# Two layers of a graph network: loads moved to ScalarE's queue, second sets of buffers, index copies between softplus halves

### What is the reference?

```python
# layer 0 (GIN)
agg = segment_sum(edge_weight[:, None] * x[src], dst)
h = relu((x + agg) @ W1 + b1) @ W2 + b2
x = layernorm(x + h)
# layer 1 (SchNet); messages go from dst to src
h1 = x @ lin1_w.T
c = 0.5 * (cos(edge_weight * pi / 10) + 1)
f = softplus(edge_attr @ nn_w1.T + nn_b1) - log(2)          # edge_attr: 50 per edge
W = (softplus(f @ nn_w2.T + nn_b2) - log(2)) * c[:, None]
agg = segment_sum(W * h1[dst], src)
x = layernorm(x + (h1 + agg) @ lin2_w.T + lin2_b)
```

### What was edited?

In the first edge stage the load of `attr` moves from SP to ScalarE, and ScalarE's order within a tile changes: the copy for the second half of this tile, the first softplus half, the copy for the first half of the next tile, the load of `attr`, the second softplus half. In the second edge stage `hid`, `dstb`, `ohT` and `h1w` have two sets with semaphores of their own (`hid` lies in the space of `wgt`), `hid` is loaded by ScalarE one tile ahead, and SP no longer waits for landed scatters (`written`) before it loads blocks; BEHIND, the number of tiles by which the sums start later, is 6 in place of 4.

```diff
-BEHIND = 4
+BEHIND = 6
...
                         for k in range(TABLES):
                             with sp.Fori(k * TABLE_TILES, min((k + 1) * TABLE_TILES, T)) as t:
-                                wait_apart(sp, z1_set, made(t, 1), passed_sp)
-                                sp.dma_start(attr[0:GAUSS + 1, :, :].rearrange("a h e -> a (h e)"), attr_cols[:, ds(t * TE, TE)]).then_inc(attr_in, 16)
                                 store_hidden(t)
...
+                        def load_attributes(t):
+
+                            act.wait_ge(z1_set, made(t, 1))
+                            act.dma_start(attr[0:GAUSS + 1, :, :].rearrange("a h e -> a (h e)"), attr_cols[:, ds(t * TE, TE)]).then_inc(attr_in, 16)
+
...
+                        def copy_indices(t, h):
+
+                            for s in range(HALF * h, HALF * h + HALF):
+                                act.wait_ge(gathered[s], 16 * (jobs.number() + 1))
+                            nc.scalar.activation(gidx[h][:, :], srci[:, ds(t * SUB + HALF * h, HALF)],
+                                                 ACT.Copy).then_inc(gidx_ready[h], 1)
+
+                        copy_indices(0, 0)
+                        act.wait_ge(attr_padded, 1)
                         with act.Fori(0, T) as t:
-                            windows = jobs.windows()
-                            with act.Fori(0, windows):
-                                j = jobs.number()
-                                jobs.read_ahead(t)
-                                for h in range(2):
-                                    for s in range(HALF * h, HALF * h + HALF):
-                                        act.wait_ge(gathered[s], 16 * (j + 1))
-                                    nc.scalar.activation(gidx[h][:, :], srci[:, ds(t * SUB + HALF * h, HALF)],
-                                                         ACT.Copy).then_inc(gidx_ready[h], 1)
+                            copy_indices(t, 1)
+                            with act.Fori(0, jobs.windows()):
                                 jobs.step()
-                            for h in range(2):
-                                soft_1(t, h)
+                            jobs.read_ahead(t)
+                            soft_1(t, 0)
+                            copy_indices(t + 1, 0)
+                            load_attributes(t)
+                            soft_1(t, 1)
...
+def freed_in_set(n, h):
+
+    return 2 * n + h + CREDIT - 1
...
-    hid = sbuf("e_hid", [P, 2, HE], f32)
+    hid = [wgt[:, TE * b:TE * b + TE].rearrange("p (h e) -> p h e", h=2) for b in range(2)]
...
-    dstb, ohT = sbuf("dstb", [P, TE], i16), sbuf("ohT", [P, TE], bf16)
-    h1w = sbuf("h1w", [P, D], bf16)
+    dstb, ohT = ([sbuf(f"{n}{b}", [P, TE], dt) for b in range(2)] for n, dt in (("dstb", i16), ("ohT", bf16)))
+    h1w = [sbuf(f"h1w{b}", [P, D], bf16) for b in range(2)]
...
-                    wait_apart(sp, oh_set, j + 1, passed_sp)
-                    sp.dma_start(dstb[:, :], dst16[ds(t, 1), :].broadcast_to([P, TE])).then_inc(dstb_in, 16)
-                    wait_apart(sp, taken, freed(j, 1), passed_sp)
-                    sp.dma_start(h1w[0:KEEP, :], h1_parts[ds(node, WIN), :].rearrange("r (k d) -> k r d", k=3)).then_inc(h1w_in, 16)
+                    wait_apart(sp, oh_set[b], n + 1, passed_sp)
+                    sp.dma_start(dstb[b][:, :], dst16[ds(t, 1), :].broadcast_to([P, TE])).then_inc(dstb_in[b], 16)
+                    wait_apart(sp, taken[b], freed_in_set(n, 1), passed_sp)
+                    sp.dma_start(h1w[b][0:KEEP, :], h1_parts[ds(node, WIN), :].rearrange("r (k d) -> k r d", k=3)).then_inc(h1w_in[b], 16)
...
             def tile_beside_sums(c, k, table):
                 t = c * 2 + (alone + k)
-                load_hidden(t)
                 load_windows(t, (alone + k) % 2)
                 find_blocks(*following(c, k))
-                written()
                 load_blocks(*following(c, k), table)
...
+            def load_hidden(t, b):
+
+                act.dma_start(hid[b][:, :, :], hid_d[ds(t + 1, 1), :, :, :].rearrange("o h p e -> p (o h) e")).then_inc(hid_in[b], 16)
+
+            def windows_of(t, b, n):
+                load_hidden(t + 1, 1 - b)
                 windows = jobs.windows()
```

More of the change, by code:

```diff
@@ L73, in edge_network_kernel @@
         nwin_d = nc.dram_tensor("nwin_d", [NGRP * P, 1], i32, kind="Internal").ap()
-        hid_d = nc.dram_tensor("hidden", [T + 1, 2, P, HE], f32, kind="Internal").ap()
+        hid_d = nc.dram_tensor("hidden", [T + 2, 2, P, HE], f32, kind="Internal").ap()
         x1_d = nc.dram_tensor("x1_d", [NPAD, D], f32, kind="Internal").ap()
@@ L78, in edge_network_kernel @@
         sorted_d = [nc.dram_tensor(f"sorted_messages{k}", [TABROWS + TE, RW], f32, kind="Internal").ap() for k in range(TABLES)]
-        srci = sb("srci", [P, T * SUB], i32)
+        srci = sb("srci", [P, (T + 1) * SUB], i32)
         dstf = sb("dstf", [P, T * SUB], f32)
@@ L171, in _ @@
                 def _(act):
-                    act.dma_start(srci[:, :], src_cols).then_inc(src_cols_in, 16)
+                    act.dma_start(srci[:, 0:COLS], src_cols).then_inc(src_cols_in, 16)
                     for i, v in enumerate((b2, nnb2, lin2b)):
@@ L251, in _ @@
                     dve.memset(slot_node[:, PARTS * SLOTS:], NPAD)
+                    dve.memset(srci[:, T * SUB:], 0)
                     dve.memset(slot_row[:, PARTS * SLOTS:], 0)
@@ L282, in _ @@
                     dve.wait_ge(src_cols_in, 16)
-                    dve.tensor_single_scalar(bucket_i, srci[:, :], 7, ALU.arith_shift_right).then_inc(parted, 1)
-                    dve.tensor_single_scalar(place_i, srci[:, :], P - 1, ALU.bitwise_and).then_inc(parted, 1)
+                    dve.tensor_single_scalar(bucket_i, srci[:, 0:COLS], 7, ALU.arith_shift_right).then_inc(parted, 1)
+                    dve.tensor_single_scalar(place_i, srci[:, 0:COLS], P - 1, ALU.bitwise_and).then_inc(parted, 1)
                     dve.wait_ge(w_in, 16)
@@ L367, in _ @@
                         prime(sp, spare[16:17, :], hid_st, zero)
-                        sp.wait_ge(attr_padded, 1)
                         end = sp.alloc_register("sp0_end")
@@ L379, in _ @@
                         store_hidden(T)
+                        sp.dma_start(hid_d[T + 1, :, :, :].rearrange("h p e -> p h e"), hid[:, :, :]).then_inc(hid_st, 16)
                         for q in range(PARTS):
@@ L385, in _ @@
                                          zero[:, :].rearrange("p (o e) -> p o e", o=1).broadcast_to([P, 2, 4 * RW])).then_inc(blocks_cleared, 16)
-                        sp.wait_ge(hid_st, 16 * (T + 2))
+                        sp.wait_ge(hid_st, 16 * (T + 3))
                         sp.wait_ge(blocks_cleared, 16 * (T + PARTS))
@@ L431, in _ @@
                                     if s % HALF == 0:
-                                        pool.wait_ge(gidx_ready[s // HALF], j + 1)
+                                        pool.wait_ge(gidx_ready[s // HALF], t + 1)
                                     wait_apart(pool, summed, SUB * j + s + 1, passed)
@@ L612, in edge_network_kernel @@
                          h1_parts, sorted_d, dstf, rank, meta, cols, basef, base, nwin, pidx, spare_rows,
-                         ones3, landed, bias3, w_sb["nn2T"], bank, aggT, slot_node, slot_row, tail)
+                         ones3, landed, bias3, w_sb["nn2T"], wgt, bank, aggT, slot_node, slot_row, tail)
         with ExitStack() as c6:
@@ L694, in in_pairs @@
         with engine.Fori(first, first + 1) as t:
-            tile(t, 1)
+            tile(t, 1, first // 2)
     even = first + first % 2
@@ L698, in in_pairs @@
         for b in range(2):
-            tile(c * 2 + (even + b), b)
+            tile(c * 2 + (even + b), b, c + even // 2)
     if past_last % 2:
         with engine.Fori(past_last - 1, past_last) as t:
-            tile(t, 0)
+            tile(t, 0, past_last // 2)
 def count_bucket(dve, counts, bucket16, cols, hits, q, b):
@@ L988, in layer1_edges @@
 def layer1_edges(nc, sem, sbuf, dst16, hid_d, h1_parts, sorted_d, dstf, rank, meta, cols, basef, base, nwin,
-                 pidx, spare_rows, ones3, landed, bias3, nn2T, bank, aggT, slot_node, slot_row, tail):
+                 pidx, spare_rows, ones3, landed, bias3, nn2T, wgt, bank, aggT, slot_node, slot_row, tail):
     f32, i32, i16, bf16 = mybir.dt.float32, mybir.dt.int32, mybir.dt.int16, mybir.dt.bfloat16
     ALU, ACT, ds = mybir.AluOpType, mybir.ActivationFunctionType, bass.ds
-    hid = sbuf("e_hid", [P, 2, HE], f32)
+    hid = [wgt[:, TE * b:TE * b + TE].rearrange("p (h e) -> p h e", h=2) for b in range(2)]
     soft2 = [sbuf(f"soft2_{h}", [P, HE], f32) for h in range(2)]
@@ L1008, in layer1_edges @@
     sums = [bank[0], bank[1], bank[6]]
[L1010 to L1013, removed]
+    hid_in, dstb_in, h1w_in, oh_set, taken = ([sem(f"{n}{b}") for b in range(2)]
```

(83 more changed lines are left out.)

### What did one profiled run look like?

How to read it: one execution, slowest core, us unless ns; L and a number is a source line. 1 busy time by engine, 2 the same in 40 slices (tenths; PEclk the granted TensorE clock), 3 DMA queues, 4 the chain that set the end, 5 groups by cost and what they waited for, 6 DMA issues and landing times. The chain is left out here.

```text
span 9318.6 us, 216512 instructions
## 1 busy us (share of the span) xinstructions
PE 6492.3 (70%) x38816; PEld 4761.7 (51%) x38817; DVE 6475.0 (69%) x20428; ACT 3467.2 (37%) x6781; POOL 6293.7 (68%) x6541
## 2 busy tenths in 40 slices
PE   2767666776777777676666667777777777777676
PEld 1444444444444444444444446666666666666665
DVE  7777777777777766666655556777777777777555
ACT  2333333333333333333544443333333333333202
POOL 2777777777777777775277777777777777777400
PEclk9787887777777777777876778989888889888887
DMA  3444444444444444444444446666666666666554
GB/s 100 147 148 149 146 144 148 146 147 143 149 146 145 149 144 146 146 147 142 146 134 132 135 133 199 211 206 206 208 208 206 205 206 208 210 206 206 175 160 147
DMA packets 803242, 1533.31 MB, mean 165 GB/s; under 512 B 193070, under 2 KB 206820, under 8 KB 802707
## 3 DMA queue, kind: packets, MB, share of 16 engines
q1 hardware_dynamic: 593415, 1093.58, 37.1%
q0 software_dynamic: 209456, 436.16, 16.0%
q10 hardware_dynamic: 348, 3.33, 0.1%
HBM read 967.92 MB, written 564.58 MB: 164 GB/s over the span
## 5 line engine op out<-in xcount | busy, mean ns | idle before, releaser
L1232 POOL DMA_INDIRECT sorted_messages<-rows,sidx x3224 | 3207.7, 995 | 1153.7 <-issue 926.6
L434 POOL DMA_INDIRECT xg<-x_rows,gidx x3224 | 3044.2, 944 | 1307.9 <-issue 1017.6
L477 PE MATMUL bank<-onehot,xg 128*128 128x42 f32 x6448 | 988.2, 304 | 1233.3 <-DMA xg<-x_rows,gidx 1222.8
L477 PEld LDWEIGHTS bank<-onehot,xg 128*128 128x128 f32 x6448 | 886.1, 210 | 1298.8 <-DMA xg<-x_rows,gidx 1285.6
L1158 PE MATMUL bank<-hot,block_rows 128*128 128x128 f32 x9312 | 1432.6, 325 | 146.0 <-DVE hot L1314 145.8
L1158 PEld LDWEIGHTS bank<-hot,block_rows 128*128 128x128 f32 x9312 | 1383.0, 239 | 177.2 <-issue 153.7
L483 PE MATMUL bank<-attr,nn 128*128 128x512 f32 x1612 | 1427.4, 1039 | 3.4 <-DVE hid L509 2.4
L631 PE MATMUL bank<-bias_b,ones 128*128 128x512 bf16 x3627 | 1116.3, 443 | 0.0
L1128 PEld LDWEIGHTS bank<-w_nn2T,e_hid 128*128 128x128 f32 x6448 | 914.2, 206 | 133.4 <-DMA e_hid<-hidden 61.4
L1285 DVE SCALAR_TENSOR_TENSOR rows<-filt,meta,bank 128x128 f32<-128x128 f32 x3224 | 905.2, 343 | 97.5 <-DVE filt L1276 45.2
L1139 PE MATMUL bank<-h1w,ohT 128*128 128x128 bf16 x3224 | 318.1, 258 | 901.9 <-DVE ohT L1261 901.3
(11 more groups left out here) (182 smaller groups left out, 8148.3 us busy)
## 6 DMA issues: line engine op xcount, KB each, us to landing
block_rows<-sorted_messages SPq DMA_DIRECT2D x389, 792.0 KB
hidden<-hid SPq DMA_DIRECT2D x404, 512.0 KB
e_hid<-hidden SPq DMA_DIRECT2D x403, 512.0 KB
sorted_messages<-zero SPq DMA_DIRECT2D x403, 264.0 KB
dstb<-dst SPq DMA_DIRECT2D x403, 256.0 KB
attr<-attr_cols SPq DMA_DIRECT2D x403, 204.0 KB
xg<-x_rows,gidx POOLq DMA_INDIRECT x3224, 4.4
sorted_messages<-rows,sidx POOLq DMA_INDIRECT x3224
```

Source lines behind the costliest of these rows:

```text
L434: pool.indirect_dma_start(xg[s][:, :], None, x_rows, bass.IndirectOffsetOnAxis(ap=gidx[s // HALF][:, s % HALF:s % HALF + 1], axis=0),).the ...
L477: nc.tensor.matmul(bank[0][:, 0:WIN], xg[s][:, :], onehot[:, s, :], start=(s == 0), stop=(s == SUB - 1)).then_inc(summed, 1)
L1232: pool.indirect_dma_start(table, bass.IndirectOffsetOnAxis(ap=sidx[b][h][:, s:s + 1], axis=0), rows[b][h][:, s, :], None).then_inc(landed[ ...
```

### How fast was the old version?

| | |
|---|---|
| median of 3 runs | 9329.31 us (9318.74 to 9339.53) |
| profiled execution, and its span | 9320.27 us, 9318.6 us |
| busy: PE, DVE, ACT, POOL | 70%, 69%, 37%, 68% |
| gathers `xg`, L434, POOL | 3224, 3044.2 us busy |
| scatters `sorted_messages`, L1232, POOL | 3224, 3207.7 us busy |
| loads of `block_rows` (one a turn, one to spare) | 389 |
| of these turns, beside tiles (SUMMING) | 298 |
| POOL's wait between the last scatter and the nodes' stage | 453.8 us |

### What was expected?

The prediction took GpSimd's issue of indirect transfers to bound both edge layers. It summed 9329 - 125 (copies) + 10 (tail) = 9214 us, put at 9230 us because some waits may be late landings, range 9145 to 9320 us.

### Faster or slower?

Slower: a run takes 0.80% more time than it did.

The changed kernel is slower: 9401.39 us (median of 9 runs, 9375.06 to 9417.31) against 9325.2 us of the kernel before (10 runs); the ratio is 1.0080, 95% interval 1.0069 to 1.0091. I had forecast 9230 us.

A forecast was written before the change was run, and what follows sets the result against it.

The forecast's parts named there:

- GpSimd sets the pace of both edge stages: Both edge layers: they go at the pace of GpSimd, which issues eight indirect transfers for each of 403 tiles.
- The 194 us of waiting that I counted: First edge layer: gathers start 1.307 us apart, back to back 1.247 us; 3223 x 0.060 = 194 us of waiting.
- Nothing to win in the second edge stage: Second edge layer: two buffer sets and loads from another queue shorten only waits GpSimd does not share; no gain expected.
- The tail grows by two turns, +10 us: Tail: two tiles fewer are summed beside the scatters, so two more turns at 5.0 us each, +10 us.
- The first gather of a tile waits for the index copy, though a row names TensorE: First edge layer: copy ends at 3004.35, the gather behind it starts at 3005.23 instead of about 3004.40.
- The copies between the softplus halves win 125 us: First edge layer: index copy after three softplus steps, 1.9 us earlier, wins about two thirds of 194 us: -125 us.
- late landings as a part that would stay as it is: First edge layer: part of the waits may be late landings no copy order cures; forecast 9230 instead of 9214 us.
- The attributes are asked for later, which PE should bear: First edge layer: attributes are asked for about 2 us later, which PE should bear; no cost in the sum.
- The way to the slower side: First edge layer: late attribute load holds up matmul, softplus, copies 0.2 us per tile, +80 us: 9410 us; slower 0.12.

### Why was the prediction wrong?

The main cause of the loss: in the changed kernel the attribute load, which keeps about three DMA engines busy for some 4 us, is asked for 1.25 us later against the tile's eight gathers. It then holds up the last gather of the tile, which lands 5.01 us after its issue in place of 3.89 us: thirteen of the sixteen increments of its semaphore come by 2.6 us in either kernel, and the last three only when the load is through. TensorE's work, an index copy and the next gathers hang on that landing. With the load alone put back on SP the changed kernel took 9298.24 us, 1.0005 of the kernel before; with the same load in SP's queue, but held until the moment of the changed kernel, it took 9365.70 us, 1.0077 of it, and the change itself stands at 1.0080.

- **GpSimd sets the pace of both edge stages: right.** Where no gather lands late (three of 51 attribute rows left out of the load, nothing else changed), the gathers of the kernel before went from 4212.8 to 4058.9 us, 40 us above 3223 x 1.247 us, which is the pace of gathers issued back to back. The 194 us of waiting that I counted were really there, and 154 of them could be had.
- **Nothing to win in the second edge stage: right.** The scatters took 4196.1 us, before 4189.4 us, and their idle time stayed at 1154 us.
- **The tail grows by two turns, +10 us: right.** Behind the last scatter the kernel needs 9.5 us more; 92 turns are summed there in place of 90.
- **The first gather of a tile waits for the index copy, though a row names TensorE: right.** In the kernel before it waits in 201 tiles, and in 197 of them it starts 0.88 to 0.90 us behind the end of the copy. The view names the copy in 48 of the 201 and TensorE in 98, although TensorE had finished with the buffer 1.86 us before the gather on average. In the tile that I took, the copy ends at 3004.35 us and the gather starts at 3005.23; the first two of these ten matmuls (two a gather) free its buffer, and they end at 3002.68:

```profile
3002.30 1.27 PE L477 MATMUL bank<-onehot,xg 128*128 128x42 f32 x10
```

- **The copies between the softplus halves win 125 us: wrong. The step that failed is that I took the landings of the gathers as given.** I counted two thirds of the waits as won by moving the copy, and late landings as a part that would stay as it is. But SP loads the attributes when TensorE is done with those of the tile before, and gathers that start earlier than that leave the load later against them. With the copies alone moved, the kernel before took 9327.24 us, 0.9998 of its time: the load was issued 1.32 us before the last gather in place of 2.12 us, and that gather landed 0.85 us later (4.74 us). The first gathers of the tiles waited 60 us less, the fifth and sixth 62 us more. The fifth reads the second four indices, and their copy starts only when the last gather of the tile before has landed. In the changed kernel the way from that gather's issue over this copy to the fifth gather takes 5.01 + 0.13 + 0.20 + 0.88 = 6.2 us on average, as long as five gathers back to back (5 x 1.247 us), so a landing later than that makes the fifth gather wait, unless the first has waited already.
- **A second chain behind the copy, which I did not count.** Two chains lead from the landing of a tile's last gather to the first gather two tiles on: over the softplus and the copy, and over TensorE's next sum, which frees the gather's buffer. Where the first gather waited for the copy (start-up left out, 141 us in all), it waited 0.72 us on average, and the second chain alone would have let it start 1.06 us earlier. The smaller of the two, added over these tiles, is 108 us: an estimate of what the copies could have won if no landing had moved. No run holds the landings fixed without shortening them, so it is not shown.
- **"The attributes are asked for later, which PE should bear": the wrong engine, and a cost put at nothing.** TensorE bears it: its matmuls waited for attributes once, 0.6 us in all, in the changed kernel. The gathers do not: the later moment alone, the load being in SP's queue both times, cost 67 us (9365.70 against 9298.24 us). I looked for who needs the load, and not for what else is being moved when it starts.
- **The way to the slower side: a time of 9410 us close to the measured one, but by luck.** It had the load land after TensorE wants it, 0.2 us too late in each tile (with the tail's 10 us, which its sum leaves out, that would be 9420 us). The view of tile `attr` of the changed kernel (issue: duration in ns, first and last start; then idle time in us, times) has no such wait:

```profile
L395 ACTq DMA_DIRECT2D attr<-attr_cols x403: 486/487/502, 174.0 to 4430.8; - x135
...
  DMA attr<-attr_cols: 0.6, 1
```

TensorE's clock is no rival cause: its mean granted clock over the gathers' span fell from 0.78 to 0.75 with the change, but it was 0.75 as well in the kernel before with 48 attribute rows, which took only 0.9826 of the time.

Why 51 rows hurt and 48 do not: the packets of one load take 10.8 us in sum with 51 rows and 10.7 us with 48, but with 51 only 2.6 are under way at a time, until 5.0 us after the issue, and with 48 they are through by 2.1 us (all in the changed kernel; 2.6 us with 48 rows in the kernel before). With 48 rows the kernel before took 0.9826 of its time and the changed one 0.9884 of it. The Trainium skill, "DMA: Bandwidth & Descriptors", section "Why a DMA increments its semaphore by 16 and not by 1", says that a transfer runs on as many engines as the largest number up to 16 that divides its slowest dimension, which would be 3 for 51 rows and 16 for 48. The traces agree: 2.6 packets at a time, and up to 16 or 17.

That the load's queue did not matter (1.0077 in SP's queue, 1.0080 in ScalarE's, both at the late moment) agrees with the same page's section "Issuing engines are not separate DMA queues", by which transfers run on the same 16 engines whichever engine issues them.

Two things stay open. That three of a gather's sixteen increments come late is shown, but not in which order the packets of the load and of the gather pass one engine. And a load of all 51 attribute rows spread over more engines was not tried; the runs with 48 rows leave out three inputs of the network and only bound what it could bring, about 160 us for the kernel before.

### What carries over to other kernels?

When a view names what ended a wait, look at the distance over many tiles: the true cause stands at a constant one (0.88 us behind the copy here), whatever engine the view names. Then look for the second chain that ends just behind it, and for the event from which both start: taking away the first wait pays only what lies between the two, here an estimated 108 of 141 us, and nothing if the common start moves. Before a transfer is moved, look at what else is in flight at its new moment, above all small gathers whose last packet everything waits for, and at how many engines the transfer runs on. A row count like 51 made a load of 204 KB a longer neighbour (5.0 us) than one of 48 rows (2.1 us, in the changed kernel).

### What did the runs show of the hardware that I had not expected?

- A load of 51 rows of 4 KB stays in transfer until 5.0 us after its issue, one of 48 rows until 2.1 us (both in the changed kernel), for the same packet time in sum (10.8 and 10.7 us).
- The last gather of a tile (64 KB) landed after 3.89 to 5.01 us on average beside the first kind of load, depending on the moment, and after 2.46 to 2.51 us beside loads of 48 or 8 rows; thirteen of its sixteen increments came by 2.6 us in both cases. Loading 8 rows in place of 48 brought nothing more (0.9879 and 0.9884).
- The queue from which the load came made no difference that could be measured at the same moment of issue (1.0077 with an interval of 1.0060 to 1.0094, and 1.0080 with 1.0069 to 1.0091).
